# Expert routing of a fused attention and mixture-of-experts block in three parts, two of its four chunks by pairwise ranks on GpSimd

### Which function is being tuned?

```python
logits = xt @ gate_w.T
scores = jax.nn.softmax(logits.astype(jnp.float32), axis=-1)
biased = scores + gate_b.astype(jnp.float32)
idx = jax.lax.top_k(biased, TOP_K)[1]
weights = (jnp.take_along_axis(scores, idx, axis=-1) * ROUTE_SCALE).astype(x.dtype)
cw = jnp.sum(jax.nn.one_hot(idx, E, dtype=x.dtype) * weights[..., None], axis=1)
h1 = jnp.einsum('td,efd->etf', xt, w1) + b1[:, None, :]
h3 = jnp.einsum('td,efd->etf', xt, w3) + b3[:, None, :]
a = swiglu(h1 * h3)
y = jnp.einsum('etf,edf->etd', a, w2) + b2[:, None, :]
routed = jnp.einsum('te,etd->td', cw, y)
# out = x + gb * (routed + shared expert)
```

### What was edited?

Routing has three parts now: chunks 0 and 1, chunk 2, chunk 3. Chunks 0 and 1 are routed by VectorE in slots 3 to 6 of the last body, and their weights are transposed in slot 10. For chunks 2 and 3 VectorE forms only the softmax sum and its reciprocal (`shares`). GpSimd does the rest in five pieces behind experts 2 to 5 and 18 to 21 (counted through all chunks): for each pair of experts it takes the difference of the biased scores, a sign, and a tie rule, adds these up to a rank, and keeps the experts with a rank below 1.5. Each GpSimd operation there waits for the one before. The normalisation of chunk 2 goes from VectorE to GpSimd. The normalisation, gate and transposes of chunk 3 move to earlier half steps, its gate ahead of the results of chunk 0 (`BACK_AT`, `FINISH_AT` 7 and 8 for chunk 0).

The diff, cut to its core:

```diff
@@
-    CWT_BY, CWT_OUT_BY = (2, 2, 17, 50), (2, 2, 17, 50)
+    CWT_AT, CWT_OUT_AT = 10, 11
+    CWT_BY, CWT_OUT_BY = {2: 20, 3: 53}, {2: 20, 3: 53}
...
-    X2T_AT, H2_AT, XN2_AT = (0, 1, 8), (1, 2, 8), 3
-    GATE_AT, LOG_AT, GEXP_AT = (3, 3, 4, 4, 6, 6, 7, 7, 11, 11, 12, 12), 11, 12
-    SCORE_AT, TOP_AT, WEIGHT_AT = 12, (12, 15), 15
+    X2T_AT, H2_AT = (0, 1, 8), (1, 2, 9)
+    GATE_AT, LOG_AT, GEXP_AT = (3, 3, 3, 3, 4, 4, 4, 4, 11, 11, 11, 11), (3, 12), (5, 13)
+    SCORE_AT, TOP_AT, WEIGHT_AT = 5, (5, 6), 6
...
-    X2T_BY, H2_BY, H2L_BY, GATE_BY, LOG_BY, GEXP_BY = 33, (35, 36), 38, 39, 39, 41
-    SCORE_BY, TOP_BY, WEIGHT_BY = 42, (43, 45), 47
-    BACK_AT, FINISH_AT = 4, 5
+    X2T_BY, H2_BY, H2L_BY, GATE_BY, LOG_BY, GEXP_BY = 26, (27, 28), 30, 30, 31, 33
+    SHARE_BY = (0, 35)
+    ROUTE_BY, NEWTON_BY = (((2, 2, 3, 4, 5, 6), (18, 18, 19, 20, 21, 22))), (9, 9, 10)
+    BACK_AT, FINISH_AT = (7, 4, 4), (8, 5, 5)
@@ gpsimd
+                    normalise2(2)
                     for c in range(EARLY):
                         split_h2(c)
...
+            def shares(part):
+                T = part_tiles[part]
+                pool.wait_ge(share_ready, part)
+                step_done(pool.tensor_tensor(lg[:, T], sc[:, T], r1[2][:, T].unsqueeze(2).to_broadcast([P, CT, NE]), ALU.mult))
+                step_done(pool.tensor_tensor(total[:], lg[:, T], gbb[:].unsqueeze(1).to_broadcast([P, CT, NE]), ALU.add))
+            def differences():
+                other = total[:].unsqueeze(2).to_broadcast([P, CT, NE, NE])
+                own = total[:].unsqueeze(3).to_broadcast([P, CT, NE, NE])
+                step_done(pool.tensor_tensor(rk[:, :, :, 0:NE], other, own, ALU.subtract))
+            def signs():
+                step_done(pool.tensor_scalar(rk[:, :, :, NE:2 * NE], rk[:, :, :, 0:NE], 0.0, 0.0, ALU.is_equal, ALU.add))
+                step_done(pool.tensor_scalar(rk[:, :, :, 0:NE], rk[:, :, :, 0:NE], 0.0, 0.0, ALU.is_gt, ALU.add))
+            def ties():
+                step_done(pool.tensor_tensor(rk[:, :, :, NE:2 * NE], rk[:, :, :, NE:2 * NE],
+                                             ahead[:].unsqueeze(1).to_broadcast([P, CT, NE, NE]), ALU.mult))
+                folded(rk[:, :, :, 0:8], rk, 8)
+            def ranks(part):
+                T = part_tiles[part]
+                folded(rk[:, :, :, 8:12], rk[:, :, :, 0:8], 4)
+                folded(rk[:, :, :, 12:14], rk[:, :, :, 8:12], 2)
+                folded(rk[:, :, :, 14:15], rk[:, :, :, 12:14], 1)
+                step_done(pool.tensor_scalar(total[:], rk[:, :, :, 14], 1.5, 0.0, ALU.is_lt, ALU.add))
+                pool.tensor_tensor(cw[:, T], total[:], lg[:, T], ALU.mult).then_inc(cw_late, 1)
...
+                    for part in (1, 2):
+                        for piece in range(5):
+                            if NX * c + n == ROUTE_BY[part - 1][piece]:
+                                routed(part, piece)
@@ vector
+            def shares(part):
+                T = part_tiles[part]
+                dve.wait_ge(exp_gate, part + 1)
+                link(dve.tensor_reduce(out=r1[1][:, T], in_=sc[:, T], axis=AX.X, op=ALU.add))
+                dve.reciprocal(r1[2][:, T], r1[1][:, T]).then_inc(share_ready, 1)
...
-                if half_step == SCORE_BY:
-                    expert_scores(1)
-                if half_step in TOP_BY:
-                    top(1, TOP_BY.index(half_step))
-                if half_step == WEIGHT_BY:
-                    expert_weights(1)
+                if half_step in SHARE_BY:
+                    shares(1 + SHARE_BY.index(half_step))
@@ tensor
+                    if last_body and i == CWT_AT:
+                        cwT_chunk(0)
+                        cwT_chunk(1)
```

More of the change, by code:

```diff
@@ L69, in block_kernel @@
     VARA_AT = 3
-    X2T_AT, H2_AT, XN2_AT = (0, 1, 8), (1, 2, 8), 3
-    GATE_AT, LOG_AT, GEXP_AT = (3, 3, 4, 4, 6, 6, 7, 7, 11, 11, 12, 12), 11, 12
-    SCORE_AT, TOP_AT, WEIGHT_AT = 12, (12, 15), 15
-    CWT_BY, CWT_OUT_BY = (2, 2, 17, 50), (2, 2, 17, 50)
-    OT_BY, DIV_BY, CT_BY, CT_OUT_BY = 4, 4, 10, 10
-    OUT_BY, RES_BY, ST2_BY, VARC_BY, NEWTON_BY, XN2_BY = 13, 13, (9, 15), 17, (11, 12, 13), 30
-    X2T_BY, H2_BY, H2L_BY, GATE_BY, LOG_BY, GEXP_BY = 33, (35, 36), 38, 39, 39, 41
-    SCORE_BY, TOP_BY, WEIGHT_BY = 42, (43, 45), 47
-    BACK_AT, FINISH_AT = 4, 5
+    X2T_AT, H2_AT = (0, 1, 8), (1, 2, 9)
[3 more added lines that the diff above has]
+    CWT_BY, CWT_OUT_BY = {2: 20, 3: 53}, {2: 20, 3: 53}
+    OT_BY, DIV_BY, CT_BY, CT_OUT_BY = 4, 4, 10, 10
+    OUT_BY, RES_BY, ST2_BY, VARC_BY, XN2_BY = 13, 13, (9, 15), 16, 23
+    X2T_BY, H2_BY, H2L_BY, GATE_BY, LOG_BY, GEXP_BY = 26, (27, 28), 30, 30, 31, 33
+    SHARE_BY = (0, 35)
+    ROUTE_BY, NEWTON_BY = (((2, 2, 3, 4, 5, 6), (18, 18, 19, 20, 21, 22))), (9, 9, 10)
+    BACK_AT, FINISH_AT = (7, 4, 4), (8, 5, 5)
     OUT_AT, RES_AT, ST2_AT = 15, 15, 1
@@ L176, in block_kernel @@
         cw = sb("cw", [P, NT, NE])
+        rk = sb("rk", [P, CT, NE, 2 * NE])
+        ahead = sb("ahead", [P, NE, NE])
+        total = sb("total", [P, CT, NE])
         r1 = [sb(f"r1_{n}", [P, NT]) for n in range(7)]
@@ L181, in block_kernel @@
         Y_BANK, Z_BANK = 6, 7
-        GATE_BANK = (A_BANK, T_BANK)
+        GATE_BANK = (A_BANK, A_BANK, T_BANK)
         half_bank = bank[O_BANK][:, 0:S]
@@ L253, in block_kernel @@
         xn2_ready = sem("xn2_ready")
-        xn2_mid = sem("xn2_mid")
         xn2_late = sem("xn2_late")
@@ L266, in block_kernel @@
         cw_done = sem("cw_done")
+        share_ready = sem("share_ready")
+        rank_step = sem("rank_step")
+        cw_late = sem("cw_late")
         cwT_mm = sem("cwT_mm")
@@ L349, in block_kernel @@
         EARLY = NC - 1
-        part_tiles = [slice(0, EARLY * CT), slice(EARLY * CT, NT)]
+        FIRST_PART = 2
+        part_tiles = [slice(0, FIRST_PART * CT), slice(FIRST_PART * CT, EARLY * CT), slice(EARLY * CT, NT)]
         var_tiles = [slice(0, 4 * TB), slice(4 * TB, 6 * TB), slice(6 * TB, NT)]
-        CWT_BANK = (O_BANK, T_BANK, T_BANK, T_BANK)
+        CWT_BANK = (S_BANK + 1, S_BANK, T_BANK, T_BANK)
         @block.sync
@@ L487, in normalise2 @@
                     pool.wait_ge(stage_ready, 4 * NB)
+                if c == 2:
+                    pool.wait_ge(x2T_done, 1)
                 for k in range(CT):
@@ L526, in _, with step_done, folded @@
                 body(b, b % 2)
+            ranked = [0]
+            def step_done(ins):
+                ranked[0] += 1
+                ins.then_inc(rank_step, 1)
+                pool.wait_ge(rank_step, ranked[0])
+            def folded(out, src, width):
+                step_done(pool.tensor_tensor(out, src[..., 0:width], src[..., width:2 * width], ALU.add))
+            def shares(part):
[3 more added lines that the diff above has]
+                step_done(pool.tensor_tensor(total[:], lg[:, T], gbb[:].unsqueeze(1).to_broadcast([P, CT, NE]), ALU.add))
@@ new lines, in routed @@
+            def routed(part, piece):
+                if piece == 0:
+                    shares(part)
+                elif piece == 1:
+                    differences()
+                elif piece == 2:
+                    signs()
+                elif piece == 3:
+                    ties()
+                elif piece == 4:
+                    ranks(part)
+            pool.wait_ge(small_in, 6 * DMA)
+            step_done(pool.tensor_tensor(ahead[:], rev[:].unsqueeze(1).to_broadcast([P, NE, NE]),
+                                         rev[:].unsqueeze(2).to_broadcast([P, NE, NE]), ALU.subtract))
@@ L527, in _ @@
+            step_done(pool.tensor_scalar(ahead[:], ahead[:], 0.0, 0.0, ALU.is_gt, ALU.add))
             pool.wait_ge(pv_mm, G * NB)
@@ L693, in body @@
                         maxima_hi(b + 1, 0)
-                    if last and i == GEXP_AT:
-                        gate_exp(0)
+                    if last and i in GEXP_AT:
+                        gate_exp(GEXP_AT.index(i))
+                    if last and i == CWT_OUT_AT:
+                        cwT_out(0)
+                        cwT_out(1)
                     if i == FOURTH_OUT_AT and has(b, -1):
@@ L763, in beside @@
                 if half_step == GEXP_BY:
-                    gate_exp(1)
-                for c in range(NC):
+                    gate_exp(2)
+                for c in CWT_OUT_BY:
                     if half_step == CWT_OUT_BY[c]:
@@ L946, in variances2 @@
                                   ALU.mult, ALU.add).then_inc(seed2_done, 1)
[L948 to L956, removed]
             def h2_full(c):
@@ L1040, in body @@
                         h_lo(b + 2, par)
+                    if last and i == LOG_AT[0]:
+                        logits_less_max(0, range(FIRST_PART))
                     if i in DIV_AT and has(b, -1):
@@ L1067, in body @@
                         h2_full(H2_AT.index(i))
[L1068 to L1071, removed]
+                    if last and i == LOG_AT[1]:
```

(39 more changed lines are left out.)

### What does the profiler show before the change?

One profiled execution on the slowest core, in us unless ns is written; L12 is line 12 of the kernel. 1 busy time (PEld: TensorE's weight loads), 2 busy tenths in 40 slices (PEclk: granted clock), 3 DMA queues, 4 the chain that ended last, 5 costly groups with the idle time before them and its releaser, 6 DMA issues.

```text
span 344.3 us, 6310 instructions
## 1 busy us (share of the span) xinstructions
PE 308.5 (90%) x1884; PEld 223.2 (65%) x1884; DVE 287.0 (83%) x566; ACT 215.2 (62%) x403; POOL 203.0 (59%) x291
## 2 busy tenths in 40 slices
PE   1696999989999999989989889999999997999973
PEld 1655766777677776757767657776767664776731
DVE  6789786888888888897858489999889999999981
ACT  4636787887878888767655624555475844564531
POOL 2175557574747567588540267648975754757760
PEclk9969999999999999999999989999999999999995
DMA  6810000100000000000000222123222112132300
GB/s 199 304 51 5 3 4 20 47 2 5 4 0 5 2 2 2 2 4 4 5 0 2 94 67 76 34 72 59 63 65 92 49 44 82 44 61 84 100 0 30
DMA packets 9435, 15.39 MB, mean 45 GB/s; under 512 B 3096, under 2 KB 3616, under 8 KB 9280
## 3 DMA queue, kind: packets, MB, share of 16 engines
q1 hardware_dynamic: 9264, 14.80, 14.2%
q10 hardware_dynamic: 144, 0.26, 0.3%
HBM read 13.67 MB, written 1.12 MB: 43 GB/s over the span
## 4 chain that ended last, share of the span: by engine, by line
PE 54%; DVE 21%; issue 9%; POOL 7%; ACT 5%; DMA 3%; POOLq 1%; ACTq 0%; DVEq 0%
PE bank L1261 9%; PE bank L1167 8%; PE bank L1233 7%; PE bank L1169 7%; PE bank L1168 7%; DVE M L875 5%; PE bank L1445 5%; PE bank L1245 5%; POOL F L537 3%; POOL F L546 2%; DVE F L1139 2%; DVE F L1091 2%; DVE F L1099 2%; ACT F L625 1%; PE bank L1293 1%
## 5 line engine op out<-in xcount | busy, mean ns | idle before, releaser
L875 DVE TENSOR_REDUCE M<-bank 128x2 f32<-128x512 f32 x128 | 85.8, 683 | 20.0 <-PE bank L1233 19.6
L625 ACT ACTIVATE F<-bank 128x512 f32<-128x512 f32 x128 | 73.5, 599 | 11.5 <-PE bank L1245 9.7
L546 POOL TENSOR_TENSOR F<-F 128x512 f32<-128x512 f32 x35 | 45.9, 1312 | 56.1 <-DVE F L1139 44.1
L1233 PE MATMUL bank<-Kx,Qst 128*128 128x512 f32 x128 | 59.8, 470 | 7.0 <-DVE M L875 6.4
L741 ACT ACTIVATE F<-bank,b 128x512 f32<-128x512 f32 x36 | 24.8, 689 | 56.1 <-PE bank L1169 56.1
L1245 PE MATMUL bank<-Qst,Kx 128*128 128x256 f32 x256 | 51.9, 285 | 0.1
L1245 PEld LDWEIGHTS bank<-Qst,Kx 128*128 128x128 f32 x256 | 46.9, 189 | 5.9 <-ACT F L625 0.8
L537 POOL TENSOR_TENSOR F<-F,cwB 128x512 f32<-128x512 f32 x32 | 46.2, 1444 | 4.3 <-DMA cwB<-cw_scratch 4.3
L459 POOL TENSOR_SCALAR Kx<-stage,cols 128x256 fp32r<-128x256 f32 x96 | 45.3, 490 | 0.0
L1445 PE MATMUL bank<-F,w 128*128 128x512 f32 x72 | 39.2, 629 | 3.3 <-DVE F L1158 1.8
L456 POOL TENSOR_TENSOR Qst<-stage,zcol 128x256 fp32r<-128x256 f32 x24 | 14.7, 613 | 44.3 <-DVE stage L858 44.3
(11 more groups left out here) (145 smaller groups left out, 626.3 us busy)
## 6 DMA issues: line engine op xcount, KB each, us to landing
cwB<-cw_scratch SPq DMA_DIRECT2D x32, 256.0 KB, 3.3
F<-in_w SPq DMA_DIRECT2D x1, 2304.0 KB, 11.4
Qst<-mhl SPq DMA_DIRECT2D x64, 4.0 KB
out_y<-ga_b SPq DMA_DIRECT2D x4, 256.0 KB, 3.5
xs<-in_x SPq DMA_DIRECT2D x3, 256.0 KB, 5.6
w<-in_w SPq DMA_DIRECT2D x1, 576.0 KB, 12.3
ga_b<-ga_scratch SPq DMA_DIRECT2D x1, 512.0 KB, 4.6
xs<-in_x ACTq DMA_DIRECT2D x1, 256.0 KB, 3.8
```

The source lines that it names most:

```text
L546: pool.tensor_tensor(av[r], X[r], sg[r], ALU.mult).then_inc(a_ready, 1)
L625: act.activation(pt[i % PE_RING], bank[ST_BANK + i % 2][:], ACT.Exp, scale=SCALE)\
L875: dve.tensor_reduce(out=M[:, par, i % 2, 2 * (i // 2):2 * (i // 2) + 2], in_=bank[S_BANK + i % 2][:].rearrange("p (a k) -> p a k", a=2), a ...
L1233: pe.matmul(bank[S_BANK + i % 2][:], Qst[par][:, g, qt * P:(qt + 1) * P], Kx[:, par, 2 * pair:2 * pair + 2, :].rearrange("p a b -> p (a b) ...
```

### What were the times without the change?

| | |
|---|---|
| time, three runs | 347.01, 355.19, 498.02 us (median 355.19) |
| profiled execution | 346.15 us, span 344.3 us |
| granted TensorE clock, mean | 0.973 |
| TensorE busy | 308.5 us (90%) |
| VectorE busy | 287.0 us (83%) |
| ScalarE busy | 215.2 us (62%) |
| GpSimd busy | 203.0 us (59%) |
| TensorE, VectorE, GpSimd busy in 190 to 200 us | 7.29, 4.94, 4.54 us |
| the same in 210 to 220 us | 10.00, 9.55, 6.35 us |
| the same in 280 to 290 us | 7.82, 9.62, 5.44 us |

### What happened to the run time?

The edit cost 3.1% of the run time.

The changed kernel takes 358.24 us (median of 4 runs, 357.73 to 358.64). The kernel before took 351.67 us in the median of its 4 runs (347.01, 348.15, 355.19 and 498.02 us); the two longest were slowed executions and are left out of the ratio of fast runs, which is 1.0306, 95% interval 1.0265 to 1.0347. That is slower by 3%, where 339.5 us was forecast. The profiled execution took 357.84 us with a span of 356.0 us, against 344.3 us before.

What follows compares the result with a forecast made beforehand. VectorE was taken to bound the kernel, closely followed by TensorE. Gains of 5 and 6 us less losses of 3.5 and 0.5 us gave 7 us off 346.15 to 347.01 us, so about 339.5 us, range 334 to 347.

Steps and rivals of the forecast that it cites:

- both large gains: Start of chunk 0, about 5 us, and VectorE's routing of chunk 3, about 6 us, were to be taken away.
- the losses, put at 4 us: Ranks on GpSimd were to cost 3.5 us in all, the last body 0.5 us.
- Start of chunk 0: Routing chunks 0 and 1 early puts the expert weights' DRAM trip behind attention, taking about 5 us away.
- VectorE freed of chunk 3's routing: Three experts beside chunk 3's routing take 17.64 us; excess 6.4 us, about 6 us of it goes.
- The ranks on GpSimd: About 5 us a chunk in four visits overshoots GpSimd's idle time, delaying VectorE: loss 3.5 us in all.
- The last body: VectorE's routing runs beside busy GpSimd, TensorE may wait at slot 10, normalisation's wait disappears: loss of 0.5 us.
- The way to the other side: GpSimd passes at twice the price, eight experts held up some 2 us each, last body +4 us: 356 us; chance 0.06.

### Why was the prediction wrong?

The prediction was 339.5 us (334 to 347 us) against 358.24 us measured: both large gains were seen rightly (3.9 and 5.9 us, where 5 and 6 us were expected), but the losses, put at 4 us, came to about 21.5 us of span (the 11.7 us that the span grew by, plus the 9.8 us gained). They are 6.4 us in the last body, 7.3 us in experts 9 to 14, 7.5 us by the ranks, and about 0.3 us that stay unassigned. Experts are counted from 0 to 35 through the four chunks.

The main cause of the measured outcome is two waits at new places in program order, each in front of work that TensorE needed. With the transposes and the gate of chunk 2 moved from slots 10 and 11 to slot 14, and ScalarE's scaling of chunk 0's result put ahead of the normalisation of chunk 3, everything else of the change kept, the span was 344.1 us instead of 356.0 us, the level of the kernel before (344.3 us), and the time 347.61 us in the median of 344.12 to 349.44 us instead of 358.24 us. The steps of the prediction that failed are therefore the 0.5 us for the last body, where 6.4 us were measured, and the missing term for chunk 1, 7.3 us; the ranks, at 7.5 us instead of 3.5 us, are a third term that was sized too small.

- **Start of chunk 0: right, somewhat too large.** The prediction took 5 us away because the expert weights would be back from DRAM in time. The first three experts took 11.10 us instead of 15.02 us, a gain of 3.9 us. VectorE's wait of 3.24 us for GpSimd went, but of its wait of 1.66 us for ScalarE, which was counted in as held by the same chain, 0.71 us stayed: ScalarE loads a table (1.28 us) and forms the sigmoid (0.63 us) at that place in both kernels, and only its two copies of expert weights (1.05 us) went from there.
- **VectorE freed of chunk 3's routing: right.** It was put at 6 us. With the ranks left out, experts 21 to 24 took 11.70 us where they had taken 17.64 us, 5.9 us less. With the ranks in place 16.02 us are left, so 4.3 us of it go back.
- **The ranks on GpSimd: mechanism right, size half of the true one.** The prediction had 3.5 us for both chunks from about 5 us of GpSimd time a chunk, at 0.61 us for each pass over 256 elements. Leaving them out took 7.5 us off the experts beside them. The way was the one named: GpSimd's product came late to VectorE three times, by 1.25 to 1.26 us, and VectorE held up TensorE by 0.48 to 1.38 us four times; without the ranks none of these waits was left. The passes were dearer than the row that they were priced by: the two comparisons took 1.26 and 1.15 us and the first sum 1.05 us, and the four visits of a chunk took GpSimd 1.4, 2.5, 1.9 and 2.7 us, 8.5 us together, where 1.1 to 1.6 us each were assumed and 0.96 us an expert were free. GpSimd's timeline of the changed kernel shows the last three visits for chunk 2; the fourth lasts from 217.91 to 220.63 us:

```profile
208.06 1.26 POOL L563 TENSOR_SCALAR rk<-rk 128x256 f32<-128x256 f32 x1
209.40 1.15 POOL L564 TENSOR_SCALAR rk<-rk 128x256 f32<-128x256 f32 x1
...
213.31 0.73 POOL L567 TENSOR_TENSOR rk<-rk,ahead 128x256 f32<-128x256 f32 x1
214.12 1.05 POOL L548 TENSOR_TENSOR rk<-rk 128x256 f32<-128x256 f32 x1
...
217.91 1.67 POOL L548 TENSOR_TENSOR rk<-rk 128x128 f32<-128x128 f32 x3
219.66 0.62 POOL L576 TENSOR_SCALAR total<-rk 128x32 f32<-128x32 f32 x1
220.37 0.26 POOL L577 TENSOR_TENSOR cw<-total,lg 128x32 f32<-128x32 f32 x1
```

- **The last body: a term far too small.** The prediction named TensorE's possible wait at slot 10 and gave the body a loss of 0.5 us in all; it was 6.4 us. TensorE waited 3.5 us there and the clock then fell to 0.52, which made the rest of the attention slow. With the transposes of the expert weights and the gate of chunk 2 at slot 14 and VectorE's program untouched, TensorE kept full clock, the first expert started at 187.03 us instead of 192.06 us, and the kernel took 352.04 us. How much of these 5.0 us is the wait and how much the clock was not taken apart.
- **Chunk 1: a cost put at nothing.** The prediction's sum has no term for what the new order of ScalarE's work does in chunk 1. The change pulls ScalarE's normalisation of chunk 3 from half step 30 to 23, in front of the scaling of chunk 0's result. ScalarE waited 3.96 us for GpSimd's Newton steps, TensorE 3.67 us for ScalarE, and TensorE then ran at half clock, so experts 9 to 14 took 7.3 us longer. With the two swapped alone the kernel took 351.58 us. The ranks had no part in it: without them the wait of 4.0 us stood unchanged. With the two swapped, experts 9 to 21 took 46.66 us, against 53.70 us in the changed kernel and 46.42 us before.
- **The way to the other side: near in time, partly by luck.** The prediction's strongest counter-case gave 356 us, inside the chance of 0.06 for slower by over 2%. It had GpSimd's passes at twice the price (8.5 us measured a chunk, against about 5 us) and a last body longer by 4 us (6.4 us measured). But it had 16 us of hold-ups beside the ranks, where 7.5 us were measured, and nothing for the stall in chunk 1, 7.3 us; these two misses nearly cancel.

What was expected did arrive, but only when both orders were mended and the ranks were left out, which chooses no top two experts in chunks 2 and 3: 340.06 us, ratio 0.9821 (0.9765 to 0.9877).

### What carries over to other kernels?

When work is pulled forward in a program that each engine runs in order, list for every moved operation what it waits for and what now stands behind it; here the transposes of the expert weights (1.03 us of TensorE's time) and a normalisation (1.65 us of ScalarE's) cost 5 us each, because attention or the scaling of chunk 0's result stood behind their wait. An idle gap of TensorE can cost more than its length: behind 3.67 us idle a pair of the second layer's matmuls (L1517) took 2.08 us instead of 1.02 us, and behind about 2.0 us idle at the same place of the program the granted clock stayed at 1.00 in one kernel and was 0.58 in another, so look at the clock behind each gap. Price work that moves to GpSimd by a row of the same operation, and weigh each visit against the idle time between two of its critical operations (0.96 us here), not against its busy share (59%).

### What did the runs show of the hardware that was not expected?

A GpSimd `tensor_scalar` comparison on 256 elements a partition took 1.15 to 1.26 us here, while GpSimd's masked copies on as many elements (L467, also `tensor_scalar`) have a mean of 0.486 us. Which part of the difference is the comparison, the stride of 16 elements between the rows of 8, or the work of VectorE beside it was not measured. GpSimd's two-input pass with both inputs broadcast (L560) took 0.61 us, no more than its two-input operation on as many elements in attention (L464, 0.61 us).

VectorE's small operations with two inputs on 64 elements took 0.22 to 0.24 us beside GpSimd's one-tensor normalisation (L500, 0.79 us each) and 1.32 to 1.36 us when they started just behind a two-input GpSimd operation of 1.3 us (L508).
